# A two-layer gated transformer block on eight cores: weight splits and refills in a new order, another share of them for VectorE, attention maxima by half

**Profile.** How to read it: one execution, slowest core, us unless ns; L and a number is a source line. 1 busy time by engine, 2 the same in 40 slices (tenths; PEclk the granted TensorE clock), 3 DMA queues, 4 the chain that set the end, 5 groups by cost and what they waited for, 6 DMA issues and landing times. The chain is left out here.

```text
span 290.8 us, 6687 instructions; the slowest of 8 cores (286.5 to 290.8 us)
## 1 busy us (share of the span) xinstructions
PE 269.4 (93%) x2723; PEld 221.7 (76%) x2723; DVE 186.8 (64%) x363; ACT 187.8 (65%) x326; POOL 169.0 (58%) x177
## 2 busy tenths in 40 slices
PE   5897999998898799999999999999999789999993
PEld 1675888886687688888888865867777567888882
DVE  3767635999569947465663736688788843764343
ACT  2579767981877568585868567778516846973550
POOL 3009797699789997969599534839445000560000
PEclk9999999999999799999999999999999957999999
DMA  6899597669996486748767570440300000000001
GB/s 163 216 334 210 185 281 231 202 117 281 288 296 241 149 291 169 265 148 219 219 189 246 158 276 2 147 147 22 127 2 0 6 0 0 2 3 0 2 0 37
DMA packets 24971, 42.66 MB, mean 147 GB/s; under 512 B 1842, under 2 KB 17260, under 8 KB 24940
## 3 DMA queue, kind: packets, MB, share of 16 engines
q1 hardware_dynamic: 24784, 42.10, 48.5%
q10 hardware_dynamic: 156, 0.13, 0.1%
HBM read 41.97 MB, written 0.26 MB: 145 GB/s over the span
## 5 line engine op out<-in xcount | busy, mean ns | idle before, releaser
L210 POOL TENSOR_TENSOR g_ws_split<-g_ws_raw,g_ws_split 128x512 bf16<-128x512 f32 x104 | 131.4, 1298 | 77.9 <-ACT g_ws_split L205 62.0
L945 PE MATMUL banks<-g_sh_zt,g_ws_split 128*128 128x256 bf16 x960 | 114.5, 275 | 7.3 <-DVE g_e_hg L1004 5.2
L945 PEld LDWEIGHTS banks<-g_sh_zt,g_ws_split 128*128 128x128 bf16 x960 | 93.8, 99 | 21.0 <-DVE g_e_hg L1004 5.9
L205 ACT ACTIVATE g_ws_split<-g_ws_raw 128x1024 bf16<-128x1024 f32 x72 | 71.9, 1053 | 13.7 <-DMA g_ws_raw<-in_L_ffn_W 11.0
L962 PE MATMUL banks<-g_ws_split,g_e_hg 128*128 128x256 bf16 x576 | 71.0, 275 | 0.1
L962 PEld LDWEIGHTS banks<-g_ws_split,g_e_hg 128*128 128x128 bf16 x576 | 56.8, 99 | 7.7 <-DVE g_kv_kt L587 0.4
L1004 DVE TENSOR_TENSOR g_e_hg<-banks,g_e_hg 128x512 bf16<-128x512 f32 x48 | 33.0, 688 | 41.6 <-ACT g_e_hg L988 41.5
L998 DVE SCALAR_TENSOR_TENSOR banks<-banks,g_eb_col,g_e_acted 128x256 f32<-128x256 f32 x64 | 28.1, 485 | 23.9 <-PE banks L945 23.9
L982 ACT ACTIVATE g_e_acted<-banks,g_eb_col 128x256 f32<-128x256 f32 x64 | 26.8, 472 | 15.9 <-PE banks L945 15.9
L988 ACT ACTIVATE g_e_hg<-banks 128x512 bf16<-128x512 f32 x48 | 28.5, 595 | 12.8 <-DVE banks L998 12.3
L210 DVE TENSOR_TENSOR g_ws_split<-g_ws_raw,g_ws_split 128x2048 bf16<-128x2048 f32 (+1 forms) x11 | 25.4, 2306 | 0.5 <-ACT g_ws_split L205 0.5
(11 more groups left out here) (264 smaller groups left out, 301.0 us busy)
## 6 DMA issues: line engine op xcount, KB each, us to landing
g_ws_raw<-in_L_ffn_W SPq DMA_DIRECT2D x23, 1024.0 KB, 9.3
g_ws_raw<-in_L_ffn_w SPq DMA_DIRECT2D x16, 512.0 KB, 4.5
g_ws_raw<-in_L_xattn_Wkv SPq DMA_DIRECT2D x3, 1024.0 KB, 8.2
g_ws_split<-in_L_xattn_Wkv SPq DMA_DIRECT2D x1, 1024.0 KB, 20.3
g_ws_split<-in_L_ffn_W SPq DMA_DIRECT2D x1, 1024.0 KB, 17.9
g_ws_raw<-in_L_xattn_Wq SPq DMA_DIRECT2D x1, 1024.0 KB, 6.2
g_ws_raw<-in_L_xattn_Wout SPq DMA_DIRECT2D x1, 1024.0 KB, 5.3
dp_ctx<-in_ctx SPq DMA_DIRECT2D x1, 512.0 KB, 4.8
```

Source lines behind the costliest of these rows:

```text
L205: act.activation(self.split[:, i % self.SPLIT, 0, cols], self.source(i)[:, cols], ACT.Copy).then_inc(self.s_high, 1)
L210: low = eng.tensor_tensor(self.split[:, i % self.SPLIT, 1, cols], self.source(i)[:, cols], self.split[:, i % self.SPLIT, 0, cols], ALU.sub ...
L945: mm = pe.matmul(self.S.ps[:, bank, i * T:(i + 1) * T], self.in_weights(which, wp)[:, k, m * P:m * P + P], self.S.zt[:, ap, k, :], start=( ...
```

**Starting point.**

| what | value |
| --- | --- |
| time, median of 3 runs | 293.0 us (292.75 to 296.61) |
| the profiled execution: its own time, span of the slowest core | 292.48 us, 290.8 us |
| spans of the cores | 286.5 to 290.8 us |
| granted TensorE clock, mean of each core | 0.973 to 0.982 |
| busy: TensorE, VectorE, ScalarE, GpSimd | 269.4, 186.8, 187.8, 169.0 us |
| 80 to 110 us: TensorE, VectorE, ScalarE, GpSimd busy, clock | 26.70, 22.39, 20.21, 28.42 us of 30, 0.94 |
| 110 to 140 us: the same | 30.00, 17.66, 21.46, 25.86 us of 30, 1.00 |
| 234 to 246 us: TensorE busy, clock | 11.05 us of 12, 0.61 |

**Reference program.**

```python
x = x + jnp.tanh(g_xattn[0]) * _L0_xattn_ref(_layernorm(x), ctx_2048, mask, W_in, b_in, g_res, g_init)
x = x + jnp.tanh(g_ffn[0])   * _L0_ffn_ref(_layernorm(x), Wg, bg, W0, b0, W1, b1, W2, b2)
x = x + jnp.tanh(g_xattn[1]) * _L1_xattn_ref(_layernorm(x), ctx_2048, Wq, Wkv, null_kv, Wout, ln_scale, ln_bias)
x = x + jnp.tanh(g_ffn[1])   * _L1_ffn_ref(_layernorm(x), ...)

# L0_ffn: 8 experts, hidden 1024, gate + up + down, top 2 of 8, every expert for every token
h = jnp.einsum('td,edh->eth', xf, W0) + b0[:, None, :]
g = jax.nn.silu(jnp.einsum('td,edh->eth', xf, W1) + b1[:, None, :])
y = jnp.einsum('eth,ehd->etd', h * g, W2) + b2[:, None, :]
out = jnp.einsum('te,etd->td', combine.reshape(n * s, NUM_EXPERTS), y)

# L1_xattn: cross attention, 16 heads of 64, one null key and value, softmax, output norm
# L1_ffn: latent attention (16 heads of 8), then a router and 8 experts, hidden 512, gelu
scores = jnp.einsum('bhsk,bhtk->bhst', Q[..., :KPH], K) / math.sqrt(KPH)
h1 = jax.nn.gelu(jnp.einsum('bsd,edf->ebsf', mla_out, w1) + b1[:, None, None, :], approximate=False)
h2 = jnp.einsum('ebsf,efd->ebsd', h1, w2) + b2[:, None, None, :]
```

**Modification.** In the first experts, VectorE makes the low parts of the up weights too (from the third expert on) and of the second chunk of key weights; GpSimd keeps the gate weights, and waits at each of VectorE's chunks in turn. The raw buffers are refilled in the order 1, 2, 0, 3, ScalarE's splits stand at the steps that `TURN` lists, and the loads and constants of the attentions stand elsewhere. The first step's products (`first_up`) go through the high weight parts of gate and up before the low ones. In both attentions the maxima are made, turned and copied for each half of the heads by itself, the exponentials are called bank by bank, and the fillers are fewer: 2 for 7 among the cross attention's scores, 4 for 10 among the latent attention's. GpSimd starts on the last chunks after the latent maxima rather than after the norm ahead of them. The waits and buffers of the halves follow from this; lines of that kind are left out.

```diff
     KEYS, FFN0, VALUES = (0, 4), 1, HALVES + 3 * E
+    REFILL = (1, 2, 0, 3)
     POOL_FIRST = {FFN0: 1, FFN0 + 1: 2, KEYS[0]: 3}
...
 
-        return i == self.OUT or any(i == self.expert(e)[2] for e in range(E))
+        return i in (self.KEYS[1], self.OUT) or any(i == self.expert(e)[2] or e > 1 and i == self.expert(e)[1] for e in range(E))
 
     def place(self, i):
 
-        return i if i < len(self.places) else (i - len(self.places)) % self.RAW
+        return i if i < len(self.places) else self.REFILL[(i - len(self.places)) % self.RAW]
 
     def source(self, i):
         return self.places[self.place(i)]
...
     def load(self, sp, i):
         if i >= len(self.places):
 
-            before = i - (len(self.places) if i < len(self.places) + self.RAW else self.RAW)
+            before = self.place(i) if i < len(self.places) + self.RAW else i - self.RAW
             sp.wait_ge(self.s_high, 2 * (before + 1))
...
+    def first_up(self, pe):
+        gate, up, down = self.chunks(0)
+        for wp in (0, 1):
+            for which, bank, done in (gate, self.GB[0], self.s_gate), (up, self.UB[0], self.s_up):
+                if wp == 0:
+                    pe.wait_ge(self.stream.s_high, 2 * (which + 1))
+                else:
+                    self.stream.ready(pe, which)
+                passes = [ap for w, ap in PASSES if w == wp]
+                for i in range(2):
+                    for ap in passes:
+                        for k in range(KD):
+                            last = wp == 1 and ap == passes[-1] and k == KD - 1
+                            mm = pe.matmul(self.S.ps[:, bank, i * T:(i + 1) * T], self.in_weights(which, wp)[:, k, i * P:i * P + P],
+                                           self.S.zt[:, ap, k, :], start=(wp == 0 and i == 0 and ap == passes[0] and k == 0),
+                                           stop=last, skip_group_check=True)
+                if wp == 1:
+                    mm.then_inc(done, 1)
...
-    def turn_maxima(self, pe, b):
-        pe.wait_ge(self.s_nmx, b + 1)
-        pe.transpose(self.S.ps[:, 4 * b + 3, 0:P], self.nmx[:, b, :], self.S.ident[:, :]).then_inc(self.s_nmxt, 1)
+    def turn_maxima(self, pe, b, half):
+        pe.wait_ge(self.s_nmx, 2 * b + half + 1)
+        pe.transpose(self.S.ps[:, 4 * b + 2 * half + 1, 0:P], self.nmx[:, b, half, :], self.S.ident[:, :]).then_inc(self.s_nmxt, 1)
...
-    def maxima(self, dve, b):
-        link = self.S.link
-        dve.wait_ge(self.s_mx, 2 * b + 2)
+    def maxima(self, dve, b, half):
+        heads = self.nmxb[:, b, :].rearrange("p (q c) -> p q c", q=2)
+        dve.wait_ge(self.s_mx, 2 * b + half + 1)
         dve.wait_ge(self.s_nnull, 1)
         dve.wait_ge(self.s_sel, 1)
+        self.S.link(dve.scalar_tensor_tensor(out=heads[:, :, 4 * half:4 * half + 4], in0=self.mx[:, b, half, :, :], scalar=-1.0,
+                                             in1=self.nnull[:, b, 4 * half:4 * half + 4, :].rearrange("p m q -> p q m"),
+                                             op0=ALU.mult, op1=ALU.min))
+        dve.tensor_copy(self.nmx[:, b, half, :], self.nmxb[:, b, :]).then_inc(self.s_nmx, 1)
+
+    def null_difference(self, dve, b):
         heads = self.nmxb[:, b, :].rearrange("p (q c) -> p q c", q=2)
-        both = []
-        for half in range(2):
-            both.append(dve.scalar_tensor_tensor(out=heads[:, :, 4 * half:4 * half + 4], in0=self.mx[:, b, half, :, :], scalar=-1.0,
-                                          in1=self.nnull[:, b, 4 * half:4 * half + 4, :].rearrange("p m q -> p q m"),
-                                          op0=ALU.mult, op1=ALU.min))
-        link(both[-1])
-        dve.tensor_copy(self.nmx[:, b, :], self.nmxb[:, b, :]).then_inc(self.s_nmx, 1)
         dve.tensor_tensor(self.dn[:, b, :, :], heads[:, :, 0:MI], self.nnull[:, b, :, :].rearrange("p m q -> p q m"),
                           ALU.subtract).then_inc(self.s_dn, 1)
...
+        TURN = (0, 1, 2, 2, 3, 4, 5, 6, 8, 9, 10, 12, 13, 14, 16, 17, 18, 20, 21, 22, 23, 24, 25, 26, 27, 28, 29, 30)
+        split_at = lambda i: TURN[i - Stream.FFN0 - 2]
...
-                if i == AHEAD + 4:
+                if i == AHEAD + 2:
+                    la.load(sp, 0)
+                    la.load(sp, 1)
+                if i == AHEAD + 3:
+                    la.load(sp, 2)
                     cross.load(sp)
                     gate1.load(sp)
-                if i == AHEAD + 6:
-                    la.load(sp)
...
-            for i in range(Stream.KEYS[1], AHEAD):
+            for i in range(Stream.KEYS[1] + 1, AHEAD):
                 W.low(pool, i)
+            cross.consts(pool)
+            la.consts(pool)
             for e in range(E):
                 for i in batch(e):
-                    if not W.on_vector(i):
+                    if W.on_vector(i):
+                        W.ready(pool, i)
+                    else:
                         W.low(pool, i)
-                if e == 0:
-                    cross.consts(pool)
-                if e == 1:
-                    la.consts(pool)
-                if e >= 2:
-                    for n in range(2 * (e - 2), min(2 * (e - 1), la.PIECES)):
-                        la.split_piece(pool, n)
+                    if e >= 2 and i == batch(e)[0]:
+                        for n in range(2 * (e - 2), min(2 * (e - 1), la.PIECES)):
+                            la.split_piece(pool, n)
...
-            pool.wait_ge(n2.s_lo, NT)
+            pool.wait_ge(la.s_nmx, 2 * NT)
...
             n0.root(act, 0)
+            W.high(act, 1, 0)
             n0.root(act, 1)
-            W.high(act, 1, 0)
+            W.high(act, 1, 1)
             n0.high(act, 0)
             n0.high(act, 1)
-            W.high(act, 1, 1)
             split(2)
...
-                if n < 3:
-                    split(Stream.FFN0 + 2 + n)
-                if 2 <= n < 4 * PER - 1:
-                    split(Stream.KEYS[1] + n)
-                elif n >= 4 * PER and n < N0 and mp < 3:
-                    split(batch(e)[mp])
+                for i in range(Stream.FFN0 + 2, REST):
+                    if split_at(i) == n:
+                        split(i)
...
-            cross.copy_maxima(act, 0)
+            cross.copy_maxima(act, 0, 0)
+            cross.exps(act, 0, 0)
+            cross.copy_maxima(act, 0, 1)
+            cross.exps(act, 0, 1)
             cross.null_share(act, 0)
-            cross.exps(act, 0, 0)
-            cross.copy_maxima(act, 1)
+            cross.exps(act, 0, 2)
+            cross.copy_maxima(act, 1, 0)
+            cross.exps(act, 0, 3)
+            cross.copy_maxima(act, 1, 1)
             cross.null_share(act, 1)
-            cross.exps(act, 0, 1)
-            for half in range(2):
-                cross.exps(act, 1, half)
+            for q in range(4):
+                cross.exps(act, 1, q)
...
             la.qk_high(act, 1, 0)
+            la.copy_maxima(act, 0, 0)
             la.qk_high(act, 1, 1)
-            la.copy_maxima(act, 0)
             la.v_high(act)
             la.exps(act, 0, 0)
+            la.copy_maxima(act, 0, 1)
             la.exps(act, 0, 1)
-            la.copy_maxima(act, 1)
-            for half in range(2):
-                la.exps(act, 1, half)
+            la.exps(act, 0, 2)
+            la.exps(act, 0, 3)
+            la.copy_maxima(act, 1, 0)
+            la.exps(act, 1, 0)
+            la.copy_maxima(act, 1, 1)
+            for i in range(1, 4):
+                la.exps(act, 1, i)
...
-                if n < N0:
+                if n == 0:
+                    ffn0.first_up(pe)
+                elif n < N0:
                     ffn0.up(pe, n)
...
-                if n == 8:
+                if n == 9:
                     gate0.turn_weights(pe)
-                if n == 10:
+                if n == 11:
                     gate0.biases(pe)
...
             cross.null_scores(pe, 0)
-            for half in range(2):
-                cross.scores(pe, 0, half)
+            cross.scores(pe, 0, 0)
             cross.null_scores(pe, 1)
-            for half in range(2):
-                cross.scores(pe, 1, half)
-            cross.turn_maxima(pe, 0)
-            S.keep_clock(pe, 0, 2)
-            for half in range(2):
-                cross.turned_scores(pe, 0, half)
-            pe.wait_ge(cross.s_mx, 3)
-            S.keep_clock(pe, 4, 3)
-            cross.turn_maxima(pe, 1)
-            S.keep_clock(pe, 4, 2)
+            cross.scores(pe, 0, 1)
+            cross.turn_maxima(pe, 0, 0)
+            cross.scores(pe, 1, 0)
+            cross.turned_scores(pe, 0, 0)
+            cross.turn_maxima(pe, 0, 1)
+            cross.scores(pe, 1, 1)
+            cross.turn_maxima(pe, 1, 0)
+            cross.turned_scores(pe, 0, 1)
             cross.turned_scores(pe, 1, 0)
+            cross.turn_maxima(pe, 1, 1)
+            S.keep_clock(pe, 6, 2)
             cross.values(pe, 0, 0)
             cross.turned_scores(pe, 1, 1)
             cross.values(pe, 0, 1)
...
```

(92 more changed lines are left out.)

75 lines of the change are left out of this document (34 added, 41 removed).

**Estimate beforehand.** From about 36 to 175 us TensorE was taken as the bound except where its feed fails, and ScalarE in the second attention from its first exponential. 5 + 1.3 + 1 + 0.5 = 7.8 us off 293.0 gives about 285.2 us, range 281.5 to 290.5.

**Effect.** Faster: a run takes 1.4% less time than it did.

| | before | changed |
| --- | --- | --- |
| time, median of 3 runs | 293.0 us (292.75 to 296.61) | 289.04 us (287.96 to 289.65) |
| ratio to the kernel before, 95% interval | | 0.9863 [0.9816, 0.991] |
| profiled execution: its time, span of the slowest core | 292.48, 290.8 us | 287.96, 286.2 us |
| spans of the cores | 286.5 to 290.8 us | 283.9 to 286.2 us |
| first transposes ahead of the cross attention, median and latest of 8 cores | 173.99, 176.32 us | 168.39, 169.17 us |

What follows compares the result with a forecast made beforehand.

Steps and rivals of the forecast that it cites:

- forecast 5 us: First experts: VectorE's larger share and ScalarE's later splits were to bring back 5 of 6.4 us lost on TensorE.
- 1.3 us for the first step: First experts' first step: high parts first was to take most of a 2.1 us wait, say 1.3 us.
- the start-up wait: Wait in the first experts' first step, given as 7.3 - 5.2 = 2.1 us; high parts first takes most of it.
- 6.4 us of loss: TensorE at 68 and 92 us: 1.95 + 2.81 us idle and 1.7 us lost clock, with ScalarE's weight waits behind the idle time.
- strongest way to the other side: VectorE waiting for splits delays low parts, TensorE idles, clock falls, also in the attentions: 300 us; chance of slower 0.05.
- forecast 0.5 us less: Cross attention: 0.5 us more was allowed as a gain, beside the second attention's 1 us.
- forecast 1 us less: Second (latent) attention: maxima by half and six fewer fillers start the first exponential about 1 us earlier.
- named as a risk: Both attentions: with fewer fillers they lose clock as well, part of the way to 300 us.
- The six fillers: Second (latent) attention: six fewer filler products, with maxima by half, were to start the exponentials about 1 us earlier.
- GpSimd's later start on the last chunks: Last weight chunks: starting later costs nothing, as they are needed some 30 us afterwards.

**Why the prediction was right in direction and twice too large.**

**Where the time went.** The main cause of the measured 4.0 us is that TensorE lost less in the first experts: on the slowest core of each profiled execution it got to the cross attention 7.15 us earlier (169.17 for 176.32 us). With both attentions put back as they were, and nothing else, the kernel took 285.58 us, 7.4 us less than the kernel before, so the experts' part alone is worth about 7 us and the new attentions gave 3.5 us of it back. The measured time lies in the forecast range of 281.5 to 290.5 us, but the outcome with the best chance, faster by over 2% (0.67), did not come: the kernel became 1.4% faster. The forecast was too low for the experts and wrong in sign for both attentions.

**The first experts (forecast 5 us, and 1.3 us for the first step): right in size, for the most part wrong in cause.** The first step ended at 34.09 us instead of 35.38 us: 1.3 us, as forecast from the start-up wait. The rest of the lead, 7.15 - 1.3 = 5.85 us, answers to the 5 us. The prediction had found 6.4 us of loss in the kernel before, at 68 us and at 92 us, and put it all on ScalarE's wait for weights from DMA. This step failed. Of the 6.4 us, 0.84 us stand behind that wait (ScalarE stood 6.08 us, and the product parts behind it came late). Another 1.11 us at 68 us were the same on all eight cores, though ScalarE's wait there was anything from 2.3 to 6.3 us: VectorE was busy with small instructions of the router, three of them 1.01 to 1.09 us long beside instructions of GpSimd's, and with a low part of its own, ahead of the hidden values' low part. In the changed kernel GpSimd does nothing at that point and the same three take 0.17 to 0.23 us. At 92 us, 2.81 us of idle time and 1.7 us of lost clock, ScalarE's wait was 0.79 us; VectorE was in the middle of constants for the later stages, from 89.11 to 95.46 us, several of them 0.9 to 1.2 us long beside GpSimd's pieces of 1.15 us. With these constants alone put back at their old step, TensorE idled 1.8 to 2.2 us at that place again and reached the cross attention 1.6 us (median) to 2.2 us (latest core) later; the clock stayed full in that run. That the first 1.11 us went for the same reason is read from the traces and was not tried by a run. I summed a wait over the span, 11.0 us in four pieces, and gave it to two stalls without looking at which piece lay before which.

**The share and the steps.** With the up weights' low parts given back to GpSimd the kernel took 291.37 us, 2.3 us more than the changed one. TensorE then stood still once, for 2.3 us on every core, behind a VectorE instruction on one column that took 5.98 us beside eight of GpSimd's pieces. With ScalarE's splits, and with them VectorE's low parts, at their old steps it took 299.4 us, 10 us more, and TensorE waited 8.5 us in three stalls on the slowest core: 4.57 us behind a scaling that took 5.01 us beside GpSimd's pieces, 2.98 us behind small instructions of the router on VectorE, and 0.97 us behind ScalarE's wait for weights. After the first two, the clock was at half for 6.9 and 3.4 us. So both runs cost time mostly where small instructions of VectorE, ahead of a hidden value's low part, meet GpSimd's pieces; how much of the 2.3 and 10 us is left when the constants are moved out of the way was not run, nor was the new refill order alone. The prediction's strongest way to the other side, 300 us, had VectorE wait in its list for splits, TensorE idle and its clock fall. The number and the idle time came in this run, but in its two long stalls VectorE was busy and not waiting. Taking turns with GpSimd added nothing that can be seen (289.1 us without it).

**The cross attention (forecast 0.5 us less, measured 1.63 us more).** This step failed. The first exponential did start earlier, 15.47 us behind the transposes instead of 16.30, but the last ended later, 25.27 us instead of 24.15 (all medians of eight cores). The last turn of maxima now stands in TensorE's list behind two groups of turned scores. Behind it wait ScalarE's copy, its null share, GpSimd's null values, its low part of a chunk (4.5 us) and its division, and GpSimd's second null values start 21.07 us behind the transposes instead of 18.76. A second chain goes through VectorE, where the last cast of the maxima took 1.97 us instead of 0.23 because GpSimd's null values ran beside it. A run that removed the collision left the stretch at 40.02 us, one that moved the null share forward made it 39.83 us: each chain hides the other. That the two together make up the 1.63 us is argued from the traces; a run with both cut wasn't made.

**The latent attention (forecast 1 us less, measured 1.15 us more).** The mechanism that was forecast is there: the exponentials started 0.7 us earlier. What was missed in the sum, though it was named as a risk, is TensorE's clock. Before (first) and after, TensorE's busy time and granted clock by stretches of 4 us:

```profile
220.00:224.00 4.00, 3.52 (x70) 1.00 0.00 0
...
228.00:232.00 4.00, 3.55 (x79) 1.00 0.01 2
...
236.00:240.00 4.00, 3.63 (x23) 0.50 0.00 0
```

```profile
220.00:224.00 4.00, 1.84 (x35) 0.81 0.00 0
...
228.00:232.00 4.00, 4.00 (x96) 0.50 0.02 4
...
236.00:240.00 4.00, 4.00 (x30) 0.56 0.00 0
```

With four fillers instead of ten and the scores drawn apart, TensorE was busy for 1.84 us of the 4 us from 220 us on, and its clock fell from 2.4 to 1.2 GHz at 222.4 us, to come back only at 239.5 us: 17.1 us, against 10.2 us before (233.2 to 243.4 us). Turned scores, values and the output products of the latent attention then ran at half speed. That this and not the order costs the time is shown by a run with five fillers more: in one execution, cores that kept the clock to 229 us or later took 26.4 us for the stretch, cores that lost it between 222 and 226 us took 27.2 to 27.6 us. The latent attention alone put back took 287.75 us. The old order is not safe from it either: two of that kernel's eight cores lost the clock at 221.1 and 222.3 us and took 27.4 us instead of 26.65. The six fillers that the prediction booked as saved time were the cheaper side of the exchange.

**GpSimd's later start on the last chunks (forecast: costs nothing).** This held: from the second router's products to the end each core took 49.12 us (median) against 49.13 us before.

**What to carry to other kernels.**

Before a stall is charged to a wait, look at the list of the engine that released it in those very microseconds: a sum of waits over the span had put 5.6 of 6.4 us on the wrong engine. Small instructions that nobody needs yet are not free where they stand between two that a bound engine waits for, least of all beside another engine's long ones that draw them out; when work or its steps move, look again at what now meets what. Splitting a handoff into halves helps only if every follower, including the off-path engine behind it, gets its half earlier, and if the engine that is made to wait keeps enough to do.

**What the runs showed of the hardware.**

Some VectorE instructions lasted as long as GpSimd's beside them: a cast of 128 columns took 1.97 us beside a GpSimd product of 1.93 us and 0.23 us when that was moved away; a scaling of 256 columns took 5.01 us and ended with four GpSimd pieces of 4.48 us in all, where its twin just before took 0.35 us; a subtraction on one column took 5.98 us and ended with the last of eight pieces, and 0.16 us right after them. At other times such instructions took 0.9 to 1.2 us, one piece's length; what decides between one piece and several was not tried. VectorE's maxima over the scores took 1.22 us with GpSimd's pieces beside them and without. The Trainium skill, "SBUF — State Buffer", section "Who interferes with whom", says that a cast or a tensor_scalar on VectorE can take the port pair that it shares with GpSimd, and that whoever comes second blocks for the whole instruction; the cast's two lengths agree with that.

TensorE's clock fell at 222.4 us, after three microseconds in which TensorE was busy for 0.65, 0.23 and 0.61 us, with no single gap longer than 1.40 us in the list of waits, and stayed at 1.2 GHz for 17.1 us although TensorE was then busy for 15.5 of the 16 us from 224 us on. In the run with five fillers more, the fall came between 222.7 and 231.1 us on the eight cores of one execution, which made their latent stretches differ by up to 1.2 us.
